# Graph network and expert layers on one core: edge lists in two buffers, node numbers built in the first stage, six weight staging buffers, and batch-norm powers last in the search of the exponents' bound

### What does this kernel compute?

```python
x = x + attention(layernorm(x))      # 8 heads: the change is here
x = x + batchnorm_experts(layernorm(x))   # 8 experts W1, W2, Wo; all weighted
x = x + neighbour_mean(layernorm(x))
x = x + routed_experts(layernorm(x))

def attention(x):
    h = einsum('ni,hio->hno', x, W)
    s, d = h . a_src, h . a_dst
    e = leaky_relu(s[:, src] + d[:, dst], 0.2)
    p = exp(e - max(e))
    den = segment_sum(p.T, dst)
    w = p / (den[dst].T + 1e-10)
    return segment_sum(w * h[:, src], dst) + x
# batch norm: g * (h - m) * rsqrt(v + 1e-3) + b
```

### What was edited?

- In `prepare`, POOL now also makes the node numbers `k["node"]` and the triangle `k["tri"]`; `bounds` no longer makes them.
- The loaded edge lists of a window have two buffers. SP loads the next window once the load before has landed and the window before the last is done. POOL copies a part of the sources (`src_in` to `src`) ahead of each part's gathers, and no longer waits for the whole window before.
- Weights are staged in six buffers and four pairs ahead, where it was two and two.
- POOL takes the powers of the batch norm after all gathers, and DVE folds the vectors at the end of the stage.

```diff
@@ -130,6 +130,8 @@
                 k["q"] = sbuf(early, "q", [P, NT + 1, 2 * H])
                 k["amax"] = sbuf(early, "amax", [P, H])
                 k["over_row"] = sbuf(early, "over_row", [1, P])
+                k["node"] = sbuf(early, "node_numbers", [P, NT])
+                k["tri"] = sbuf(early, "tri_after", [P, P])
                 phase(prepare, a, k, scratch)
                 phase(project_attention, a, k, scratch)
                 phase(bounds, a, k, scratch)
...
@@ -202,6 +205,11 @@
             gp.affine_select(out=k["ident"][:, :], in_=k["ident"][:, :], compare_op=ALU.not_equal, fill=1.0,
                              base=0, pattern=[[-1, P]], channel_multiplier=1).then_inc(consts, 1)
             gp.memset(k["zeros"][:, :], 0.0).then_inc(consts, 1)
+            gp.iota(node_i[:, :], [[P, NT]], base=0, channel_multiplier=1).then_inc(consts, 1)
+            gp.memset(k["tri"][:, :], 1.0).then_inc(consts, 1)
+            gp.wait_ge(consts, 7)
+            gp.affine_select(out=k["tri"][:, :], in_=k["tri"][:, :], compare_op=ALU.is_gt, fill=0.0,
+                             base=0, pattern=[[1, P]], channel_multiplier=-1).then_inc(consts, 1)
 
             gp.wait_ge(listed, 64)
             gp.wait_ge(tiles_ok, 1)
...
@@ -594,16 +603,15 @@
     bn_s, bn_b = k["bn_s"], k["bn_b"]
     bn_v = [sbuf(ctx, f"bn_v{i}", [P, NB]) for i in range(2)]
     mhalf = sbuf(ctx, "mhalf3", [P, NB])
-    W_full = [sbuf(ctx, f"mW_full{i}", [P, 2, KB, D]) for i in range(2)]
+    STAGED, AHEAD = 6, 4
+    W_full = [sbuf(ctx, f"mW_full{i}", [P, 2, KB, D]) for i in range(STAGED)]
     bb = sbuf(ctx, "b_bb", [P, NT, H])
     sh = sbuf(ctx, "b_shift", [P, NT, H])
     pp = sbuf(ctx, "b_pp", [P, NT, 2 * H])
     an = sbuf(ctx, "b_an", [P, NT, H + 1])
     u = sbuf(ctx, "b_u", [P, NT])
     blank = sbuf(ctx, "b_blank", [P, NA])
-    node_i = sbuf(ctx, "b_node_i", [P, NT], I32)
-    node = sbuf(ctx, "b_node", [P, NT])
-    tri = sbuf(ctx, "b_tri", [P, P])
+    node, tri = k["node"], k["tri"]
     ones = sbuf(ctx, "b_ones", [P, P])
     ut = sbuf(ctx, "b_ut", [NT, 1])
     row = sbuf(ctx, "b_row", [1, P])
@@ -615,8 +623,9 @@
     tot = sbuf(ctx, "b_tot", [1, 2])
     tail = sbuf(ctx, "b_tail", [1, P])
     blist = sbuf(ctx, "b_list", [1, P + 1], I32)
+    src_in = sbuf(ctx, "b_src_in", [P, 2, WT], I32)
     src = sbuf(ctx, "b_src", [P, WT], I32)
-    dstb = sbuf(ctx, "b_dst", [P, WT * P], I32)
+    dstb = sbuf(ctx, "b_dst", [P, 2, WT * P], I32)
     ST = sbuf(ctx, "b_ST", [P, 2, TT, P])
     zr = sbuf(ctx, "b_zr", [P, WT, H])
     zz = sbuf(ctx, "b_zz", [P, TT, H])
...
@@ -690,6 +700,7 @@
             edge = sp.alloc_register("b_sp_edge")
 
             def window(r, n, w):
+                sp.wait_ge(staged, r * 32 + 32)
                 sp.wait_ge(z_done, r * THIRDS + THIRDS)
                 hold(sp, passed)
                 e0 = sp.value_load(k["visits"][0:1, bass.ds(n, 1)], min_val=0, max_val=ET * P)
@@ -697,10 +708,11 @@
                 sp.reg_mul(edge, edge, WT * P)
                 sp.reg_add(edge, edge, e0)
                 at = sp.snap(edge, min_val=0, max_val=EROWS * P - WT * P)
-                sp.dma_start(src[:, :], scratch["src_p"][bass.ds(at, WT * P)].rearrange("(p c) -> p c", c=WT)).then_inc(staged, 16)
-                sp.dma_start(dstb[:, :], scratch["dst_p"][bass.ds(at, WT * P)].rearrange("(x c) -> x c", x=1)
+                sp.dma_start(src_in[:, bass.ds(r % 2, 1), :].rearrange("p x c -> p (x c)"), scratch["src_p"][bass.ds(at, WT * P)].rearrange("(p c) -> p c", c=WT)).then_inc(staged, 16)
+                sp.dma_start(dstb[:, bass.ds(r % 2, 1), :].rearrange("p x c -> p (x c)"), scratch["dst_p"][bass.ds(at, WT * P)].rearrange("(x c) -> x c", x=1)
                              .to_broadcast([P, WT * P])).then_inc(staged, 16)
             first, rest = scans(sp, "b_sp", window)
+            sp.sem_inc(staged, 32)
             first()
             sp.wait_ge(pp_ok, 2)
             with nc.allow_non_contiguous_dma(reason="two factors a node and head"):
@@ -718,22 +730,16 @@
         def _(gp):
             gp.memset(mhalf[:, :], -0.5).then_inc(const, 1)
             gp.memset(ones[:, :], 1.0).then_inc(const, 1)
-            gp.memset(tri[:, :], 1.0).then_inc(const, 1)
-            gp.iota(node_i[:, :], [[P, NT]], base=0, channel_multiplier=1).then_inc(const, 1)
-            gp.wait_ge(const, 4)
-            gp.affine_select(out=tri[:, :], in_=tri[:, :], compare_op=ALU.is_gt, fill=0.0,
-                             base=0, pattern=[[1, P]], channel_multiplier=-1).then_inc(const, 1)
-            for i in range(2):
-                gp.wait_ge(bn_copied, i + 1)
-                gp.tensor_scalar(bn_v[i][:, :], bn_cols[i][:, 4, :], BN_EPS, None, ADD).then_inc(bn_eps, 1)
-                gp.wait_ge(bn_eps, i + 1)
-                gp.tensor_tensor(bn_v[i][:, :], bn_v[i][:, :], mhalf[:, :], ALU.pow).then_inc(bn_pow, 1)
 
             def window(r, n, w):
-                gp.wait_ge(staged, r * 32 + 32)
+                gp.wait_ge(staged, r * 32 + 64)
                 hold(gp, passed)
                 for t in range(THIRDS):
-                    gp.wait_ge(z_done, r * THIRDS + (t + 1))
+                    gp.wait_ge(z_done, r * THIRDS + (THIRDS + t + 1))
+                    hold(gp, passed)
+                    at = slice(t * TT, (t + 1) * TT)
+                    gp.tensor_copy(src[:, at], src_in[:, bass.ds(r % 2, 1), at].rearrange("p x c -> p (x c)")).then_inc(src_ok, 1)
+                    gp.wait_ge(src_ok, r * THIRDS + (t + 1))
                     hold(gp, passed)
                     for j in range(t * TT, (t + 1) * TT):
                         gp.indirect_dma_start(out=zr[:, j, :], out_offset=None, in_=scratch["tab_s"],
@@ -742,6 +748,12 @@
             first, rest = scans(gp, "b_pool", window)
             first()
             rest()
+            gp.wait_ge(const, 2)
+            for i in range(2):
+                gp.wait_ge(bn_copied, i + 1)
+                gp.tensor_scalar(bn_v[i][:, :], bn_cols[i][:, 4, :], BN_EPS, None, ADD).then_inc(bn_eps, 1)
+                gp.wait_ge(bn_eps, i + 1)
+                gp.tensor_tensor(bn_v[i][:, :], bn_v[i][:, :], mhalf[:, :], ALU.pow).then_inc(bn_pow, 1)
 
         @block.vector
         def _(v):
@@ -752,13 +764,11 @@
                 c[0] += 1
                 ins.then_inc(dv, 1)
                 v.wait_ge(dv, c[0])
-            v.sem_inc(z_done, THIRDS)
+            v.sem_inc(z_done, 2 * THIRDS)
             step(nc.vector.tensor_tensor(bb[:, :, :], AD, A, ADD))
             nc.vector.tensor_reduce(u[:, :], bb[:, :, :], AX.X, MAX).then_inc(u_ok, 1)
             nc.vector.tensor_copy(an[:, :, 0:H], AD).then_inc(an_ok, 1)
             nc.vector.memset(an[:, :, H:H + 1], 1.0).then_inc(an_ok, 1)
-            v.wait_ge(const, 5)
-            nc.vector.tensor_copy(node[:, :], node_i[:, :]).then_inc(an_ok, 1)
             v.wait_ge(u_T, 1)
             nc.vector.tensor_reduce(ut[:, :], ps_u[0:NT, 0:P], AX.X, MAX).then_inc(ut_ok, 1)
             v.wait_ge(row_T, 1)
...
@@ -794,13 +804,13 @@
                 step(nc.vector.tensor_copy(part[2], q_left[:, :, :]))
 
             def window(r, n, w):
-                v.wait_ge(staged, r * 32 + 32)
+                v.wait_ge(staged, r * 32 + 64)
                 hold(v, passed)
 
                 def build(t):
                     nc.vector.tensor_tensor(
                         ST[:, t % 2, :, :],
-                        dstb[:, :].rearrange("q (p c) -> q c p", c=WT)[:, t * TT:(t + 1) * TT, :],
+                        dstb[:, bass.ds(r % 2, 1), :].rearrange("q x (p c) -> q (x c) p", c=WT)[:, t * TT:(t + 1) * TT, :],
                         node[:, bass.ds(n, 1)].rearrange("p (x y) -> p x y", x=1).to_broadcast([P, TT, P]),
                         ALU.is_equal).then_inc(ST_ok, 1)
                 build(0)
@@ -820,7 +830,7 @@
                     v.wait_ge(z_dv, r * (3 * THIRDS) + (3 * t + 3))
                     hold(v, passed)
                     nc.vector.tensor_tensor(zrun[:, :, :], zrun[:, :, :], zz[:, :, :], MAX).then_inc(z_done, 1)
-                    v.wait_ge(z_done, r * THIRDS + (THIRDS + t + 1))
+                    v.wait_ge(z_done, r * THIRDS + (2 * THIRDS + t + 1))
                     hold(v, passed)
             first, rest = scans(v, "b_dve", window)
 
@@ -831,9 +841,6 @@
                 step(nc.vector.tensor_reduce(to[:, :], ps_u[0:1, i * P:(i + 1) * P], AX.X, MAX))
 
             def fold():
-                for i in range(2):
-                    v.wait_ge(bn_T, i + 1)
-                    nc.vector.tensor_copy(bn_cols[i][:, :, :].rearrange("p n c -> p (n c)"), ps_b[i][:, 0:5 * NB]).then_inc(bn_copied, 1)
                 for i in range(2):
                     v.wait_ge(bn_pow, i + 1)
                     v.wait_ge(bn_copied, i + 1)
@@ -864,7 +871,6 @@
                     c[0] += 1
                     v.wait_ge(dv, c[0])
 
-            fold()
             make_list(0, k["listed"])
```

(34 more changed lines are left out.)

### What does the profiler show before the change?

The page is one execution under the profiler, slowest core; times in us unless marked ns, Lnnn a source line. Parts: engine busy times, 40 slices in busy tenths (PEclk is TensorE's granted clock), DMA queues, the critical chain, the costliest instruction groups (busy, mean ns, idle before and its releaser), DMA issues. The chain is left out here.

```text
span 6224.3 us, 102398 instructions
## 1 busy us (share of the span) xinstructions
PE 4939.6 (79%) x33931; PEld 4419.3 (71%) x33932; DVE 4064.2 (65%) x10205; ACT 1783.7 (29%) x4090; POOL 4153.4 (67%) x4057
## 2 busy tenths in 40 slices
PE   5328999999999999999995666666666666666887
PEld 4327999999999999999994555555555555555887
DVE  6426898888889888888983344343343443445676
ACT  3202444444444444444441000000000000003554
POOL 1347777777777777777754777777777777772323
PEclk9658999999999999999997887888778877888999
DMA  7555555555555555555533555555555555553221
GB/s 220 139 151 144 149 150 146 150 152 149 150 150 150 146 149 152 149 149 150 149 102 103 133 137 140 134 140 136 134 143 135 133 142 134 134 138 99 79 66 51
DMA packets 607064, 848.88 MB, mean 136 GB/s; under 512 B 247933, under 2 KB 421097, under 8 KB 605955
## 3 DMA queue, kind: packets, MB, share of 16 engines
q0 software_dynamic: 181728, 505.88, 30.8%
q1 hardware_dynamic: 377673, 272.90, 17.1%
q10 hardware_dynamic: 47194, 64.19, 3.0%
HBM read 728.24 MB, written 116.75 MB: 136 GB/s over the span
## 5 line engine op out<-in xcount | busy, mean ns | idle before, releaser
L1265 POOL DMA_INDIRECT m_ring<-tab_a,m_src x1764 | 1988.6, 1127 | 674.7 <-issue 507.2
L1890 POOL DMA_INDIRECT eb_rows<-tab_b,eb_src x1764 | 1735.9, 984 | 545.5 <-issue 537.0
L2140 PE MATMUL eb_acc<-eb_rows,eb_S 128*128 128x257 f32 x3528 | 1079.6, 474 | 431.1 <-DMA eb_rows<-tab_b,eb_src 429.9
L2140 PEld LDWEIGHTS eb_acc<-eb_rows,eb_S 128*128 128x128 f32 x3528 | 845.2, 244 | 627.7 <-DMA eb_rows<-tab_b,eb_src 458.8
L1546 PE MATMUL m_acc<-m_V,m_S 128*128 128x264 f32 x3528 | 865.1, 391 | 0.0
L1546 PEld LDWEIGHTS m_acc<-m_V,m_S 128*128 128x128 f32 x3528 | 648.9, 192 | 94.3
L1943 DVE TENSOR_TENSOR eb_sum<-eb_acc,eb_sum 128x257 f32<-128x257 f32 x98 | 41.8, 427 | 997.2 <-PE eb_acc L2140 983.7
L1667 ACT ACTIVATE mh_high<-m_ps,bn_b,bn_s 128x256 fp32r<-128x256 f32 x784 | 442.1, 564 | 744.4 <-PE m_ps L568 744.4
L556 DVE TENSOR_TENSOR mh_low<-mh_full,mh_high 128x512 fp32r<-128x512 f32 x784 | 544.6, 695 | 104.8 <-ACT mh_full L1667 60.5
L1656 ACT ACTIVATE mh_full<-m_ps,bn_b,bn_s 128x256 f32<-128x256 f32 x784 | 401.1, 564 | 673.2 <-DVE mh_low L556 348.8
L1340 DVE TENSOR_TENSOR m_V<-m_ring,m_V 128x1280 f32<-128x1280 f32 (+1 forms) x392 | 532.6, 1359 | 13.4
(11 more groups left out here) (392 smaller groups left out, 10236.5 us busy)
## 6 DMA issues: line engine op xcount, KB each, us to landing
m_dstb<-dst_p SPq DMA_DIRECT2D x196, 320.0 KB
m_dstb<-dst_p SPq DMA_DIRECT2D x196, 256.0 KB
m_ring<-tab_a,m_src POOLq DMA_INDIRECT x1764
eb_rows<-tab_b,eb_src POOLq DMA_INDIRECT x1764, 2.8
routed<-rXR ACTq DMA_DIRECT2D x49, 513.0 KB, 8.2
xw_stage<-in_L_ffn_w_dram ACTq DMA_DIRECT2D x16, 1024.0 KB, 8.6
over<-b_blank SPq DMA_DIRECT2D x9, 1452.0 KB, 15.4
mOV<-over SPq DMA_DIRECT2D x49, 264.0 KB, 4.8
```

Of the source, the lines that this page charges most:

```text
L1265: gp.indirect_dma_start(out=ring[:, j, :], out_offset=None, in_=scratch["tab_a"], in_offset=bass.IndirectOffsetOnAxis(ap=src[:, j:j + 1], ...
L1890: gp.indirect_dma_start(out=rows_[q.par][j][:, t, 0:D], out_offset=None, in_=scratch["tab_b"], in_offset=bass.IndirectOffsetOnAxis(ap=src_ ...
L2140: last_i = nc.tensor.matmul(ps_acc[j][:, 0:NR], S[q.par][j][:, t, :], rows_[q.par][j][:, t, :], start=t == 0, stop=t == WT - 1)
```

### How long did it take before?

| what | us |
|---|---|
| time, median of 3 runs | 6230.12 (6217.81 to 6231.11) |
| the profiled execution: its time | 6226.8 |
| its span in the trace | 6224.3 |
| `bounds`, from the first issue to the first instruction of `overflow` | 201.30 to 391.13 |
| the nine stores of zeros to `over`, issued from SP | from 341.60, over 35.15 |
| PE / DVE / POOL busy, whole span | 4939.6 / 4064.2 / 4153.4 |

### Faster or slower?

Change in run time: -0.34%.

The changed kernel takes 6208.41 us (median of 6 runs, 6204.27 to 6213.75), the kernel before 6231.11 us on the same chip: 22.7 us less, a ratio of 0.9966 [0.9956, 0.9977]. The profiled spans are 6202.6 and 6224.3 us.

The account below looks back on a forecast made before the run. In the 190 us bound-search stage, GpSimd's gathers and the waits between windows set the time. The terms 9 + 27 - 12 - 5 + 3 = 22, plus 3 for collisions, give 25 us gained: 6205 us, range 6187 to 6220.

Parts of the forecast that it names:

- The first gather, 9 us earlier: Start of the bound search: with node numbers ready and powers moved, first gather near 217 instead of 226.2, about 9 us gained.
- 27 us from the two waits of 16.12 and 11.24 us: Last three windows: GpSimd runs through without these idle times, VectorE's weight work falling under the gathers; 27 us gained.
- 12 us lost to the copies: GpSimd's new source copies, one for each of 24 parts, guessed at 0.5 us each with the wait; 12 us lost.
- 5 us lost to the powers at the end: Powers, 6 us, after the last gather beside the closing arithmetic, and a possible start-up, may lengthen the stage some 5 us.
- the way to 6253 us: Strongest way to the other side: 9.56 us start-up met again in four windows and at the powers; 48 us lost.
- 3 us gained as the stores of zeros no longer end the stage: End of the stage: zero stores, issued a window earlier, no longer end it; 3 us gained.
- 3 us for fewer collisions of GpSimd with VectorE: Search stage: 3 us gained, added to the sum of 22, for fewer collisions of GpSimd with VectorE.

### Why was the prediction right, and where its steps missed?

The forecast of 6205 us, with 6187 to 6220 as its range, held against 6208.4, and the waits that it wanted gone did go. Its sum was 25 us and the measured gain 22.7, but this closeness is in part luck: several terms were mis-sized and their errors cancelled, and the stage itself became only 18.2 us shorter. Of the other 4.5 us, 0.9 are in the stages ahead and 2.6 in those behind; 1.0 is the difference between the medians and the two profiled executions.

**The main cause.** GpSimd's gathers now run through the last three windows of edges without a wait, because the lists of each window are loaded a window ahead. With only the loads put back to the time when VectorE is done with the window before, waits of 10.25 and 11.29 us came back, the stage was 21.3 us longer, and the kernel took 6227.6 us beside 6227.0 us for the kernel before. That run still pays 17.0 us for the copies that the second buffer needs. With the second buffer and the copies both taken away the kernel took 6214.7 us, so 12.3 us of the gain stay without the edge part.

The stage can be followed from the kernel before to the changed one in three steps. The node numbers alone shorten it by 7.7 us (189.83 to 182.09). The edge buffers and the weight buffers together shorten it by 20.4 us more: that is all that differs between the kernel with the node numbers alone (182.09) and the changed kernel with the powers put first again (161.70). Moving the powers last lengthens it by 9.95 us (161.70 to 171.65).

In the middle step, counted from the stage's start, the last gather is done 11.5 us earlier (162.0 to 150.5); VectorE's last use of gathered data follows it after 1.5 us instead of 5.0; and the barrier no longer waits for the stores of zeros, behind which SyncE had come 6.0 us after VectorE (380.9 against 374.9). These make 21.0 us, of which the step into the next stage takes 0.6 back. So nearly half of the 20.4 us stand at the end of the stage, where the stores, issued a window earlier, are out of the way.

**The first gather, 9 us earlier.** Nearly right in size, wrong in cause for a part. It came 7.7 us earlier, at 218.6, of which 0.9 belong to the stages ahead. The landing of the destination list decides it, as the prediction said. The prediction credited this to the node numbers and to the powers being out of the way. The node numbers did it alone: with them and both powers still in front, the first gather stood at 218.66 us. GpSimd had to wait for the edge list until 217.5 us in any case, and start-up and powers fit into that wait: the powers ended at 218.5.

**27 us from the two waits of 16.12 and 11.24 us.** They vanished as forecast; 0.79 us is left at each place, and that belongs to the copies. The prediction put the weight buffers in the same term, because VectorE entered the second window 21.5 us behind its first gather. With two weight buffers put back, VectorE entered it 18.6 us later again and the stage grew by 1.3 us only. Once loads run a window ahead, VectorE catches up behind the gathers. With one edge buffer its lag does count: the wait ahead of the third window was 15.50 us in the kernel with the node numbers alone and 10.71 us with six weight buffers. The two parts mend some of the same time, so their gains can't be added. Counted from the stage's start, the last gather was done at 162.0 us with neither part, at 152.3 with six weight buffers alone, at 149.0 with the edge part alone and at 147.5 with both (the first of the four with the powers first, the others with the powers last).

**12 us lost to the copies.** The sign was right and the size too small. A copy takes 0.19 us and the gather behind it starts 0.79 us later, where gathers otherwise follow each other after 0.30. Two kernels that differ by the copies alone have stages of 192.92 and 175.88 us: 17.0 us, or 0.71 for each of 24.

**5 us lost to the powers at the end.** Mis-sized: the loss is 9.95 us. The prediction feared, as the way to 6253 us, that the start-up would be met again by the copies of all four windows and by the powers. It was met once: 7.57 us idle ahead of the first batch-norm instruction, 347.92 to 355.50, and never at a copy. With one small instruction at the start of the stage, which took the start-up inside the wait for the edge list, the stage was 6.5 us shorter and the kernel took 6201.5 us beside 6227.0 us for the kernel before. What the prediction left out is that GpSimd's drain ends 6 us after its last power (362.09 to 368.05) and holds the barrier. With the powers put back first, the drain ends before VectorE is done (357.3 against 358.5).

The Trainium skill, page "GPSIMD Engine Reference", section "2.1 Instruction dispatch", says that the first call of a freshly loaded GpSimd routine costs some 6 us of loading, with no instruction visible for it. The traces agree in kind and show longer idle times: 9.56 us ahead of the node numbers in the kernel before, 7.57 ahead of the powers after it, 9.10 when it was called forth early.

**3 us gained as the stores of zeros no longer end the stage.** Mis-sized. They did end it before: SyncE reached the barrier at 387.8 us and VectorE at 381.4, so they cost 6.4 us there. The prediction didn't count that the last gathers come back later beside the stores: from the end of the last gather's issue to VectorE's last use of its data it was 4.9 us before (370.81 to 375.73) and is 1.5 us now (347.92 to 349.42). In the four kernels whose SyncE reached the barrier behind the last gather's data it was 4.8 to 5.0 us, in the four others 1.3 to 2.3; that the stores' traffic does it is not shown by a run of its own. GpSimd's late powers hold the barrier in place of the stores, so the 6.4 us come out in full only with the powers put back first.

**3 us for fewer collisions of GpSimd with VectorE.** Right in sign: the 72 gathers were busy 78.9 us before and 73.6 us after, 5.3 less. With two weight buffers put back, or with one edge buffer, they were busy 75.1 and 74.7 us, so either part alone gives most of it. The Trainium skill, page "Trainium Architecture — The Big Picture", section "What this means for kernel authors", says that VectorE and GpSimd share a port to SBUF that only one can hold at a time. The trace fits it: in the kernel before, gathers issued while VectorE split weights mostly took 1.72 us instead of 0.94, and ended 0.8 us behind the split.

```profile
277.07 1.23 DVE L556 TENSOR_TENSOR mW_low<-mW_full,mW_high 128x1024 fp32r<-128x1024 f32 x1 [2.05 <-ACT mW_high L949]
277.40 1.72 POOL L739 DMA_INDIRECT b_zr<-tab_s,b_src  x1 [0.30 <-issue]
...
279.42 0.94 POOL L739 DMA_INDIRECT b_zr<-tab_s,b_src  x1 [0.30 <-issue]
```

### What carries over to other kernels?

Before moving work off the front of an engine, look at what that engine waits for behind it: here 6 us of powers and a start-up of 9 us stood in a wait for a load that would have been there anyway, and moving the same work to the end of the stage cost 9.95 us. When an engine is given work at the end of a stage, count its drain and its start-up, and read which engine reached the barrier last. When two parts of a change mend the same wait, undo each in turn and both together; each undone alone may look almost worthless: here 1.3 us for the weight buffers and 4.2 us for the edge buffers, where both together are worth 20.4 us once the powers are out of the way. When a part brings a cost of its own, as the copies here, undo it with its cost and without.

### What did the runs show of the hardware?

- GpSimd's start-up is invisible as an instruction: 6.91 to 9.56 us of idle time ahead of the first arithmetic or iota of this stage, which follows an all-reduce on GpSimd in the stage before. That the all-reduce brings it on is not shown. Memsets, integer copies and gathers ran without it, and where one small instruction had met it, the powers did not meet it again.
- GpSimd's drain at a barrier ended about 6 us after its last instruction in the changed kernel and with the powers first: at 368.05 after a power that ended at 362.09, at 357.3 after a gather that ended at 351.3. In the kernel before, beside the stores of zeros, it was 7.8 us: at 378.6 after a gather that ended at 370.8.
- A copy of three columns on GpSimd, 0.19 us of work, cost 0.71 us of a gather sequence. The gather behind it waits for its semaphore and starts 0.79 us after the copy, where gathers follow each other after 0.30.
